# Softmax shift moved into ScalarE's exponential, spectral products of both parities in one matmul, attention tails over six images

**Profile.** One profiled execution on the slowest core, in us unless ns is written; L12 is line 12 of the kernel. 1 busy time (PEld: TensorE's weight loads), 2 busy tenths in 40 slices (PEclk: granted clock), 3 DMA queues, 4 the chain that ended last, 5 costly groups with the idle time before them and its releaser, 6 DMA issues.

```text
span 25195.3 us, 439070 instructions
## 1 busy us (share of the span) xinstructions
PE 21248.0 (84%) x168474; PEld 7358.0 (29%) x168474; DVE 21160.1 (84%) x18089; ACT 20756.4 (82%) x20079; POOL 19555.9 (78%) x17886
## 2 busy tenths in 40 slices
PE   7778888888888888888888888888888879999999
PEld 1212222222222222222222222222222224457777
DVE  9999999999999999999999999999999981111111
ACT  8879999999999999999999999999999899960000
POOL 8999999999999999999999999999999960000000
PEclk9999999999999999999999999999999999999999
DMA  0000000000000000000000000000000000011111
GB/s 10 1 2 2 2 4 2 4 2 4 2 4 2 2 4 2 4 1 4 2 4 2 4 2 4 2 4 2 4 2 3 2 19 19 23 30 44 44 43 42
DMA packets 239941, 225.16 MB, mean 9 GB/s; under 512 B 145454, under 2 KB 163630, under 8 KB 237774
## 3 DMA queue, kind: packets, MB, share of 16 engines
q1 hardware_dynamic: 237422, 195.96, 3.0%
q0 software_dynamic: 352, 0.07, 0.0%
HBM read 170.74 MB, written 16.86 MB: 7 GB/s over the span
## 4 chain that ended last, share of the span: by engine, by line
POOL 38%; DVE 29%; PE 18%; issue 12%; ACT 2%; POOLq 0%; DVEq 0%; DMA 0%; ACTq 0%; SPq 0%
POOL arena L583 38%; DVE arena L948 23%; PE xps L1251 9%; PE acc L1261 4%; DVE arena L875 4%; PE e_ps L1099 3%; PE acc L1086 2%; ACT arena L705 1%; DVE arena L861 1%; PE acc L1238 0%; DVE xps L920 0%; DVE arena L874 0%; POOLq L577 0%; PE xps L1207 0%; DVE arena L896 0%
## 5 line engine op out<-in xcount | busy, mean ns | idle before, releaser
L583 POOL TENSOR_SCALAR arena<-arena 128x1024 f32<-128x1024 f32 x17856 | 19541.6, 1125 | 1042.9 <-PE acc L1086 998.7
L948 DVE SCALAR_TENSOR_TENSOR arena<-xps,arena 128x992 f32<-128x992 f32 (+1 forms) x16000 | 18711.0, 1249 | 188.5 <-POOL arena L583 170.8
L705 ACT ACTIVATE arena<-arena 128x1024 f32 (+1 forms) x16384 | 17191.7, 1139 | 1677.3 <-PE e_ps L1099 1666.2
L1086 PE MATMUL acc<-arena 128*32 128x512 f32 x83456 | 10064.7, 609 | 3321.7 <-DVE arena L948 3310.1
L1099 PE MATMUL e_ps<-arena 128*32 128x512 f32 x65536 | 7910.7, 601 | 319.0 <-ACT arena L705 311.5
L1086 PEld LDWEIGHTS acc<-arena 128*32 128x32 f32 x83456 | 2418.0, 111 | 10551.8 <-DVE arena L948 6202.6
L1099 PEld LDWEIGHTS e_ps<-arena 128*32 128x32 f32 x65536 | 2036.2, 111 | 5352.6 <-issue 4216.4
L719 ACT ACTIVATE arena<-arena 128x1024 f32<-128x1024 f32 x3008 | 3258.6, 1142 | 238.1 <-PE acc L1086 238.0
L1018 DVE COPY arena<-xps 128x512 f32<-128x512 f32 x640 | 442.4, 691 | 3442.1 <-PE xps L1251 3441.8
L1251 PE MATMUL xps<-arena 128*128 128x512 f32 (+3 forms) x8192 | 2360.0, 438 | 19.7 <-issue 13.9
L781 ACT ACTIVATE arena<-xps 128x512 f32<-128x512 f32 x384 | 229.3, 597 | 2411.3 <-PE xps L1251 2411.3
(11 more groups left out here) (137 smaller groups left out, 1804.6 us busy)
## 6 DMA issues: line engine op xcount, KB each, us to landing
arena<-padded_filters SPq DMA_DIRECT2D x512, 256.5 KB, 3.1
arena<-in_x SPq DMA_DIRECT2D x32, 512.0 KB, 5.6
arena<-tokens_after_attention SPq DMA_DIRECT2D x17, 512.0 KB, 4.5
arena<-arena SPq DMA_DIRECT2D x16, 512.0 KB, 5.4
tokens_after_attention<-arena SPq DMA_DIRECT2D x16, 512.0 KB, 4.7
out<-arena SPq DMA_DIRECT2D x16, 512.0 KB, 4.2
arena<-in_L_ffn_M_phi_plus SPq DMA_DIRECT2D x16, 256.0 KB, 2.9
arena<-in_L_ffn_M_phi_minus SPq DMA_DIRECT2D x16, 256.0 KB, 3.4
```

The costliest lines, as they stand in the source:

```text
L583: last = v.tensor_scalar(slot_tile(un, s, q, grp).rearrange("p (h w) -> p h w", h=H), tap_of(src, p.base[q]), BIG, nw[:, c, p.base[q], o:o ...
L705: last = nc.scalar.activation(tring[:, (r % TRING) * GROUPS + j, :], kT[:, bass.ds(at, HW)], ACT.Tanh, bias=qT[:, bass.ds(at + (tile * P + ...
L948: last = v.scalar_tensor_tensor(here(t), there(xbuf(xk)), nw[:, c, tap, o:o + 1], here(t), ALU.max, ALU.add)
L1086: last = mm(acc[ROWS * grp:ROWS * (grp + 1), k * BANK:(k + 1) * BANK], hot, slot_tile(un, s, q, grp)[:, k * BANK:(k + 1) * BANK], start=Fa ...
```

**Old kernel.**

| | before |
|---|---|
| time, median of 3 | 25,200.63 us (25,164.54 to 25,267.71) |
| the profiled execution's own time | 25,197.11 us |
| span of the profiled execution | 25,195.3 us |
| TensorE busy | 21,248.0 us (84%) |
| VectorE busy | 21,160.1 us (84%) |
| ScalarE busy | 20,756.4 us (82%) |
| GpSimd busy | 19,555.9 us (78%) |

**Task.**

```python
# layer 0: two "adder" convolutions: out[co] = -sum |patch - w[co]|, batch norm, a gate, relu(out + x)
# layer 1 on tokens t (1024 positions x 128):
h = tanh(q[:, :, None, :] + k[:, None, :, :] + bh)       # every query with every key
e = einsum('bqkd,d->bqk', h, Wa[:, 0]) + ba[0]
e = exp(e - max(e, axis=-1, keepdims=True))
e = e * mask                                              # only keys i-1, i, i+1 stay
a = e / (sum(e) + EPS);  t = t + einsum('bqk,bkd->bqd', a, inputs)
# then 16 causal spectral filters (plus and minus), each followed by a 128x128 product,
# for four lengths (full, 1/2, 1/4, 1/8 of the sequence), and a 3-tap recent part
```

**Patch.** Three parts. (1) `score` no longer subtracts the maximum from the three kept scores: it stores the sums and, in one 128x1 instruction, the negated maximum; ScalarE's exponential in `finish` takes that as its bias, in eight instructions (one for each tile) where one was. (2) In `mix`, one matmul covers both parities of a segment: four matmuls for a filter where there were eight, over the same columns; `acc` is laid out by halves of the sequence, and the last addition is split in two. (3) The eleven attention tiles left for the last phase lie beside six images, two an image at most, where they lay beside four, three an image at most.

```diff
-TAIL = 5
+TAIL = 7
-        scores3 = take(2 * TILES * 3)
+        scores3, minus_max = take(2 * TILES * 3), take(2 * TILES)
-        SCORE = 5
+        SCORE = 4
 def stage(engine, image):
-            image(0, [(n - 2, 5), (n - 2, 6), (n - 2, 7)], None)
-            image(1, [(n - 1, 0), (n - 1, 1), (n - 1, 2)], n - 2)
-            image(2, [(n - 1, 3), (n - 1, 4), (n - 1, 5)], None)
-            image(3, [(n - 1, 6), (n - 1, 7)], None)
-            image(4, [], n - 1)
+            image(0, [(n - 2, 5), (n - 2, 6)], None)
+            image(1, [(n - 2, 7), (n - 1, 0)], None)
+            image(2, [(n - 1, 1), (n - 1, 2)], n - 2)
+            image(3, [(n - 1, 3), (n - 1, 4)], None)
+            image(4, [(n - 1, 5), (n - 1, 6)], None)
+            image(5, [(n - 1, 7)], None)
+            image(6, [], n - 1)
 # ScalarE, finish
-                of_image = scores3[...]
-                nc.scalar.activation(expd[:, :, 0:3], of_image, ACT.Exp).then_inc(fin_act, 1)
+                at = parity(img)
+                for t in range(TILES):
+                    last = nc.scalar.activation(expd[:, t, 0:3], scores3[:, bass.ds(at * (TILES * 3) + 3 * t, 3)], ACT.Exp,
+                                                bias=minus_max[:, bass.ds(at * TILES + t, 1)])
+                last.then_inc(fin_act, 1)
 # VectorE, score
-                s.link(dve, v.tensor_scalar(m_cur, m_cur, col["ba"], None, ALU.subtract))
-                s.link(dve, v.tensor_reduce(e_cur, prod, AX.X, ALU.add))
-                s.link(dve, v.tensor_scalar(scores3[:, bass.ds(parity(img) * (TILES * 3) + 3 * k, 3)], e_cur, m_cur, None, ALU.subtract))
+                s.did(v.tensor_scalar(minus_max[:, bass.ds(parity(img) * TILES + k, 1)], m_cur, col["ba"], -1.0, ALU.subtract, ALU.mult))
+                s.did(v.tensor_reduce(scores3[:, bass.ds(parity(img) * (TILES * 3) + 3 * k, 3)], prod, AX.X, ALU.add))
 # VectorE, the end of an image
-                v.tensor_tensor(result..., residual..., acc[:, :].rearrange("p (a t) -> p t a", a=2), ALU.add).then_inc(result_ready, 1)
+                for k in range(BANKS):
+                    mine = slice(k * BANK, (k + 1) * BANK)
+                    last = v.tensor_tensor(result[:, mine]..., residual[:, mine]..., acc[:, mine].rearrange("p (a t) -> p t a", a=2), ALU.add)
+                last.then_inc(result_ready, 1)
 # TensorE
+            def positions(lo, hi):
+                k = lo // (HALF // 2)
+                return acc[:, k * BANK:(k + 1) * BANK].rearrange("p (a t) -> p a t", a=2)[:, :, lo - k * HALF // 2:hi - k * HALF // 2]
 def mix(n):
-                    for par in range(2):
-                        for r, (lo, hi) in enumerate(SEGS):
-                            last = mm(acc[:, par * HALF + lo:par * HALF + hi], mf[:, k, odd, r, :], conv_out[:, n % 3, par, lo:hi], ...)
+                    for r, (lo, hi) in enumerate(SEGS):
+                        last = mm(positions(lo, hi), mf[:, k, odd, r, :], conv_out[:, n % 3, :, lo:hi], ...)
```

More of the change, by code:

```diff
@@ L202, in build @@
         row = small[0:1, 8:40].rearrange("p (a b) -> p a b", b=4)
-        m_cur, e_cur = small[:, 40:41], small[:, 41:44]
+        m_cur = small[:, 40:41]
         s8, r8 = small[:, 44:52], small[:, 52:60]
@@ L646, in finish @@
                 act.sem_inc(act_turn, 1)
-                of_image = scores3[:, bass.ds(parity(img) * (TILES * 3), TILES * 3)].rearrange("p (t j) -> p t j", j=3)
-                nc.scalar.activation(expd[:, :, 0:3], of_image, ACT.Exp).then_inc(fin_act, 1)
+                at = parity(img)
[3 more added lines that the diff above has]
+                last.then_inc(fin_act, 1)
             def post(img, step):
@@ L1033, in image @@
                 dve.wait_ge(out_stored, (b + 1) * 16)
-                v.tensor_tensor(result.rearrange("p (t a) -> p t a", a=2), residual.rearrange("p (t a) -> p t a", a=2),
-                                acc[:, :].rearrange("p (a t) -> p t a", a=2), ALU.add).then_inc(result_ready, 1)
+                for k in range(BANKS):
+                    mine = slice(k * BANK, (k + 1) * BANK)
+                    last = v.tensor_tensor(result[:, mine].rearrange("p (t a) -> p t a", a=2), residual[:, mine].rearrange("p (t a) -> p t a", a=2),
+                                           acc[:, mine].rearrange("p (a t) -> p t a", a=2), ALU.add)
+                last.then_inc(result_ready, 1)
                 dve.wait_ge(result_ready, b + 1)
@@ L1237, in recent @@
                             for r, (lo, hi) in enumerate(SEGS):
-                                mm(acc[:, par * HALF + lo:par * HALF + hi], mu[:, tap, r, :], uT[:, src, 1 + lo - back:1 + hi - back],
-                                   start=(tap == 0 and r == 0), stop=False, skip_group_check=True)
+                                mm(positions(lo, hi)[:, par, :], mu[:, tap, r, :], uT[:, src, 1 + lo - back:1 + hi - back],
+                                   start=(par == 0 and tap == 0 and r < 2), stop=False, skip_group_check=True)
                 def filter_sums(n, par):
@@ L1258, in mix @@
                         pe.wait_ge(filt_copied[par], b * NK + (n + 1))
-                    for par in range(2):
-                        for r, (lo, hi) in enumerate(SEGS):
-                            last = mm(acc[:, par * HALF + lo:par * HALF + hi], mf[:, k, odd, r, :], conv_out[:, n % 3, par, lo:hi],
-                                      start=False, stop=(n == NK - 1), skip_group_check=True)
+                    for r, (lo, hi) in enumerate(SEGS):
+                        last = mm(positions(lo, hi), mf[:, k, odd, r, :], conv_out[:, n % 3, :, lo:hi],
+                                  start=False, stop=(n == NK - 1), skip_group_check=True)
                     last.then_inc(filt_mixed, 1)
@@ L1271, in image @@
                     filter_sums(n, 1)
-                    if beside:
+                    if beside[1:]:
                         tanh_quad(*beside[1])
```

**Forecast.** VectorE was taken to pace the convolutions, with GpSimd binding after the change, and TensorE to be nearly full in the last phase. Gains of 500 us and some 100 us from 25,200.63 us gave 24,590 us, range 24,380 to 24,850.

**Outcome.** New time over old: 0.968, so faster.

| | before | after |
|---|---|---|
| time, median of 3 | 25,200.63 us | 24,407.38 us (24,395.07 to 24,408.29) |
| the profiled execution's own time | 25,197.11 us | 24,395.07 us |
| last GpSimd tile starts (end of the convolutions) | 20,610.0 us | 20,068.7 us |
| from there to the end of the span | 4,585.3 us | 4,324.5 us |

The ratio is 0.968 (95% interval 0.9647 to 0.9712): faster. Of the 802.1 us that the profiled span lost, 541.3 came out of the convolutions and 260.8 out of what follows them.

A forecast was written before the change was run, and what follows sets the result against it.

The forecast's parts named there:

- the convolutions': Convolution phase: with VectorE relieved, GpSimd binds; at most about 890 us can be won, somewhat over half counted on: 500 us.
- the last phase's: Last phase, TensorE busy 992.8 of 1,000 us: joined products save nearly nothing, spreading the attentions some 100 us.
- the tiny 128x3 subtraction: End of each score in the convolutions: costs 8,500 ns while GpSimd is busy, 963 us in all 128; the change removes it.
- The new 128x1 instruction: Score, negated maximum: shaped like a neighbouring TensorScalar of 214 ns, so about 0.2 us and no stall.
- The slower way that the prediction named: New 128x1 instruction stalls, eight exponentials delay the finish, longer stretch beside filters costs: 25,350 us; slower given chance 0.02.
- three engines that share a ring: Convolutions: three engines within 5% of each other share a ring of five quads, a reason for counting only 500 us.
- VectorE's other lumps stay: Convolutions: VectorE's other lumps stay, a reason for counting on only somewhat over half of about 890 us.
- the one on the joined products: Last phase, TensorE: small products of 262 to 394 ns already overlap, so halving their number saves nearly nothing.
- The spreading: Last phase: attentions at two quads a filter instead of three let filters fill what ScalarE leaves open: some 100 us.
- ScalarE's exponentials: Finish of the scores: seven more small exponentials an image on ScalarE, which its slack holds.

**Why the prediction was nearly right, and where its sum was wrong.**

24,590 us was forecast, in a range from 24,380 to 24,850; 24,407 was measured, near the lower end. Of the two terms of the sum the convolutions' was nearly right (500 us forecast, 541 measured) and the last phase's was not (100 and 261).

**The main cause** is as forecast: the tiny 128x3 subtraction that ended each score held VectorE for 8.5 us in the mean while GpSimd worked beside it, and the change leaves it out. With the score part alone the kernel took 24,656 us, 562 less than the kernel before. When the subtraction stayed and was only cut into three 128x1 instructions, each took 0.2 us and the kernel 24,698 us, 520 less. So what counted was the form of the instruction, not its arithmetic, its place, or the engine that does it; the 42 us between the two no run takes apart. GpSimd, whose tiles share the ring with VectorE's, stood idle 529 us less in the kernel after, about what the convolutions gained.

**The new 128x1 instruction does not stall**, as the prediction took from its neighbour of the same shape: 212 to 216 ns in all 128 cases. The slower way that the prediction named, that it would, did not come.

**The convolutions' gain was put at 500 us**, somewhat over half of the 890 that GpSimd's own busy time seemed to leave. It was 541. The prediction's reason for not counting more was three engines that share a ring. The traces show another reason beside that: the wait for GpSimd moved to the next instructions that have it. The 128x24 product of the probabilities rose from 0.56 to 11.9 us in the middle case, the relu behind the gate from 1.7 to 10.6, together 257 us of the 963 that the subtraction had cost. With the reciprocals in PSUM, so that this product reads one SBUF operand, it took 0.18 us and the changed kernel came down by another 159 us (by the ratios; 128 by the medians). A sum that took the old short times of these lines for granted, as the prediction's "VectorE's other lumps stay" did, missed this. The product had been short where VectorE, held up at the score before, had left GpSimd without room in the ring, so that GpSimd paused every four tiles; in the kernel after GpSimd ran for at least 227 us without a break in front of one such wait. The relu had been short otherwise: in 12 of 15 cases it got through behind one GpSimd tile, in the middle of a run.

**The step that failed is the one on the joined products**: they "already overlap, so halving their number saves nearly nothing". With the matmul part alone the kernel took 24,994 us, 224 less. The prediction found no room because it counted 159 filters in 1,000 us (636 records over 256 columns, four a filter), and so 4.0 clocks for every column. Those 636 records stand in a stretch of 1,100 us; in 1,000 us there are 578, 144.5 filters. The images' ends say the same: 221.4 us for 32 filters is 6.9 us each, 145 in 1,000 us. With 3,584 columns a filter and 6,144 for each image's recent taps and normalization that is some 546,000 columns, 4.4 clocks of 2.4 GHz for each, at a granted clock of 1.00. After the change, 205.6 us an image, the same count gives 4.1. So 7% of an image's time was open, most of it in the narrow matmuls: the columns of the products (`mix`) are the same in both kernels, and their time went from 2.15 to 1.74 us a filter when 16 records became eight, each twice as wide, and the narrowest went from 64 columns to 128. Records of 128 columns and more show no cost beyond their columns: 1.74 us over the 2,048 columns of the products' records after, and 4.32 us over the 5,120 of the filter sums', are 0.85 and 0.84 ns a column. By that, each of the eight 64-column records cost 54 ns for its columns and 51 ns more, about what one over 128 costs. What the extra is (a weight load that isn't hidden, or the issue of a matmul) no run here separates.

**The spreading was put at 100 us** and gave 21 us of the last phase when done alone (25,186 us, ratio 0.999, interval 0.9981 to 1.0), so that it can hardly be told from nothing. The prediction set 12.6 us of ScalarE against 11.4 of TensorE for each filter with three quads of tanh beside it, and this rested on the same wrong count: a filter cost TensorE 6.9 us, not 6.3. In an image with three tiles TensorE was busy 415.9 of 422 us, so it was nearly full there as well. Measured, three tiles took 422 to 428 us an image, two 350 to 357 and none 221: the tile that is taken out saves some 70 us in one place and costs some 65 in another.

The two parts help each other a little: the last phase lost 196 us with the matmuls joined alone, 21 with the spreading alone, and 261 with both, 44 more than the two together. Of these 44, 19 lie in the first six images (2,072.6 us before, 2,006.7 and 2,047.9 with one part, 1,962.8 with both). There the joined matmuls alone gained 8 to 9 us in each image with three tiles, of the 15 that 0.48 us for each filter would make: ScalarE was busy 406.8 of 413 us in the first (its tanh alone takes 403, 384 tiles of 1.05 us), and the spreading moves this limit away. The other 25 lie in the ten images without attention that the spreading does not touch (208.1 us against 205.6). With the matmuls joined alone TensorE stood 2.3 us in such an image for nothing that the profile shows, with both parts it did not; why stays open.

The two errors of the last phase were of opposite sign, and that they cancel in part is luck: what was put at nothing gave 196 us alone, what was put at 100 gave 21. ScalarE's exponentials cost what was expected: 25.5 us for 128 where 16 took 3.3; no run times them alone.

**What to carry to other kernels.**

A VectorE instruction whose time in the trace is ten times that of its neighbours of the same size may be waiting, though the profile counts it as busy: lay GpSimd's timeline over it. Give such an instruction a form that does not wait (single columns, one operand in PSUM), but expect the wait to turn up at the next instruction of the waiting kind, and look through the trace after for lines that grew without being touched.

Before calling an engine full, divide a stretch by what it finished, make sure that the count and the time are of the same stretch, and check the quotient against a mark that comes once in each round (the last addition of an image). Here a count over 1,100 us divided by 1,000 hid the whole gain of a change.

**What the runs showed of the hardware that was not expected.**

- The stall mostly lasts not for one GpSimd instruction (1.1 us), but until GpSimd runs out of work: 6.6 and 11.9 us in runs of at least 50 and 227 us. In the kernel before, 110 of the 114 subtractions beside GpSimd got through at the last tile of an unbroken run (less than 0.1 us between tiles) or after it; in the kernel after all 13 products and 14 of the 15 relus did.
- It is not always so. In the kernel before, 12 of the 15 relus took 1.67 us, got through behind one GpSimd tile, and the next tile took 1.56 to 1.61 us instead of 1.11, with four more behind it. With the score part alone, 7 of the 13 products got through after 3.5 to 7.7 us with three tiles or more to follow. What decides between the two, no run here shows.
- A product of two SBUF operands over 128x24 took 11.9 us beside GpSimd; with one operand in PSUM, in the same place, 0.18 us. The 128x1 TensorScalar took 0.21 us in every case, beside GpSimd or not.
- An fp32 matmul record over 64 columns takes TensorE about as long as one over 128 (an estimate: 105 ns, worked out above).
